# A decoder layer with routed experts: router logits carried as eight extra columns of the residual stream

## The edit

The logits are carried linearly. With the router's weights centred (their mean over the width taken off), a token's logits are its third norm's reciprocal deviation times the centred router applied to the residual, plus the bias. The kernel folds that product into the value weights and the output weights at the start, so that the attention outputs have 264 columns instead of 256; the residual's own eight columns are made from the first norm's input times its deviation (std1). The third norm's output h3, its transposes, its eviction and the logit matmuls are gone; router_logits multiplies the last eight columns by the deviation and adds the bias. To make room, PSUM is dealt out anew (the values now lie in banks 3 and 4, the first half of the queries and of z in bank 4, scores in bank 5), with other waits, the output product is split in two halves, and the order on some engines changes.

```diff
-        ps_v = bank[3][0:T, :].rearrange("t (g d) -> t g d", g=G)
-        ps_s = bank[4][0:T, 0:GT].rearrange("t (g k) -> t g k", g=G)
-        ps_qt = [bank[n][:, 0:GT].rearrange("p (g t) -> p g t", g=G) for n in (5, 0)]
-        ps_z = [bank[n][:, 0:GT].rearrange("p (g t) -> p g t", g=G) for n in (5, 7)]
+        ps_v = psum[0:T, 3:5, VCOL:]
+        ps_s = bank[5][0:T, 0:GT].rearrange("t (g k) -> t g k", g=G)
+        ps_qt = [bank[n][:, 0:GT].rearrange("p (g t) -> p g t", g=G) for n in (4, 0)]
+        ps_z = [bank[n][:, 0:GT].rearrange("p (g t) -> p g t", g=G) for n in (4, 5)]
...
             def first_v(p):
                 wait(pe, d_x1, p)
                 wait(pe, g_h1T, p + 1)
+                if live(p - 1):
+                    wait(pe, a_qt, (p - 1) * HALF + 1)
                 for g in range(G):
                     for c in range(HALF):
-                        m = pe.matmul(ps_v[:, g, c * P:(c + 1) * P], h1T_sum[:, c, g], wself[:, 2, c],
-                                      start=True, stop=True)
+                        m = pe.matmul(ps_v[:, g, c * P:c * P + VW], h1T_sum[:, c, g], wval[:, c],
+                                      start=(c == 0), stop=True, skip_group_check=True)
...
             def cross_z(p, slot):
                 for c in range(HALF):
+                    if c == 1:
+                        wait(pe, d_base, p)
                     for g in range(G):
                         if c == 0:
                             wait(pe, a_xpT, p * G + g + 1)
+                            if live(p + 1):
+                                wait(pe, d_x1, p + 2)
...
-            def cross_out(p):
-                wait(pe, d_z, (p + 1) * HALF)
+            def cross_out(p, c):
+                wait(pe, d_z, p * HALF + c + 1)
...
-            def router_transposes(p):
...
-            def router_logits(p):
...
+            act.wait_ge(pe_wvr, 1)
+            act.activation(wval[:, 0, P:P + E], ps_wvr[:, 0:E], ACT.Copy)
+            act.activation(wval[:, 1, 0:E], ps_wvr[:, E:2 * E], ACT.Copy).then_inc(a_wvr, 1)
...
-                    p = s - 1
-                    if g == 0 and live(p):
-                        norm(p, 2, 1 - k, h3, lambda g: row[:, 1 - k, g, 0:D], a_h3, pe_h3T)
...
+            def residual_logits(p, slot):
+                wait(dve, a_v, p + 1)
+                wait(dve, g_rs[0], p + 1)
+                dve.tensor_tensor(xs[:, slot, :, D:], v[:, :, DX:], std1[:, slot].rearrange("t (g e) -> t g e", e=1
+                                                                                     ).to_broadcast([T, G, E]), ALU.mult
+                                  ).then_inc(d_xr, 1)
...
-            def router_bias(p):
-                wait(dve, pe_lg, p + 1)
-                dve.tensor_tensor(lg[:, :, :], ps_lg,
-                                  wrt[0:T, HALF * E:].rearrange("t (g e) -> t g e", g=G), ALU.add).then_inc(d_lg, 1)
+            def router_logits(p, slot):
+                wait(dve, g_rs[2], p + 1)
+                dve.wait_ge(d_x2, p + 1)
+                for g in range(G):
+                    a = dve.scalar_tensor_tensor(out=lg[:, g], in0=row[:, slot, g, ROW:], scalar=rs[2, slot][:, g:g + 1],
+                                                 in1=rbias[:, g], op0=ALU.mult, op1=ALU.add)
+                a.then_inc(d_lg, 1)
...
                 pool.tensor_tensor(rs[n, slot][:, :], ve[n][:, :], mhalf[0:T, :], ALU.pow).then_inc(g_pow[n], 1)
                 pool.wait_ge(g_pow[n], p + 1)
+                if n == 0:
+                    wait(pool, d_xr, p - 1)
+                    pool.tensor_tensor(std1[:, slot], rs[n, slot][:, :], ve[n][:, :], ALU.mult)
                 pool.tensor_tensor(nm[n, slot][:, :], rs[n, slot][:, :], nmean[n][:, :], ALU.mult
                                    ).then_inc(g_rs[n], 1)
...
                 if live(s):
                     cross_z(s, k)
+                    cross_out(s, 0)
...
                 if live(s + 1):
                     cross_transposes(s + 1)
                 if live(s):
-                    cross_out(s)
+                    cross_out(s, 1)
```

More of the change, by code:

```diff
@@ L35 @@
 BIG = 1e30
-C_RSTD, C_SHIFT, C_PROB, C_ID, ROW = D, D + 1, D + 2, D + 3, D + 4
+C_ID, C_PROB, C_SHIFT, C_RSTD, X0 = range(5)
+ROW = X0 + D
+DX = D + E
+VW = P + 2 * E
+VCOL = 512 - 2 * VW
 NTOK = B * T
@@ L161, in build @@
         nm = {(n, k): sb(f"nm{n}{k}", [T, G]) for n in range(2) for k in range(2)}
+        std1 = sb("std1", [T, 2, G])
         for k in range(2):
@@ L189, in build @@
         eo = sb("eo", [P, RING, D])
-        bank = [stack.enter_context(nc.psum_tensor(f"bank{n}", [P, 512], F32)) for n in range(8)]
+        psum = stack.enter_context(nc.psum_tensor("bank", [P, 8, 512], F32))
+        bank = [psum[:, n] for n in range(8)]
         ps_T = bank[0][:, 0:HALF * GT].rearrange("p (c g t) -> p c g t", c=HALF, g=G)
@@ L202, in build @@
[L202 to L204 removed]
+        ps_v = psum[0:T, 3:5, VCOL:]
+        ps_vals = ps_v.rearrange("t g (c i) -> t g c i", c=HALF)[:, :, :, 0:P]
+        ps_vr = ps_v[:, :, P:P + 2 * E]
+        ps_y = ps_v[:, :, 0:DX]
+        ps_s = bank[5][0:T, 0:GT].rearrange("t (g k) -> t g k", g=G)
@@ L210, in build @@
-        TILE_BANKS = (1, 2, 3, 5, 6, 7, 3)
+        ps_o = psum[0:T, 6:8, VCOL:VCOL + DX]
+        ps_wr, ps_wvr, ps_wor = (bank[7][:, n:n + 2 * E] for n in (0, 2 * E, 4 * E))
+        ps_wvo = psum[:, 6:8, 0:DX]
+        ps_bqk = bank[7][:, DX:DX + HALF]
+        ps_bvo = bank[4][0:T, 0:DX]
+        TILE_BANKS = (1, 2, 3, 4, 6, 7, 3)
         ps_tile = [bank[n] for n in TILE_BANKS]
-        l_ident, l_cst, l_self, l_fold, l_bfold, l_router, l_wexp, l_bexp = (
-            sem(n) for n in ("l_ident", "l_cst", "l_self", "l_fold", "l_bfold", "l_router", "l_wexp", "l_bexp"))
+        l_ident, l_cst, l_self, l_value, l_route, l_fold, l_wout, l_bfold, l_wexp, l_bexp = (
+            sem(n) for n in ("l_ident", "l_cst", "l_self", "l_value", "l_route", "l_fold", "l_wout", "l_bfold", "l_wexp", "l_bexp"))
@@ L220, in build @@
         s_out = [sem(f"s_out{n}") for n in range(RING)]
[L222 to L230, removed]
+        (pe_h1T, pe_q, pe_k, pe_v, pe_s, pe_pT, pe_y, pe_h2T, pe_qt, pe_xs, pe_xpT, pe_z, pe_o,
+         pe_rank, pe_fold, pe_wr, pe_wvr, pe_wor, pe_eT, pe_ey) = (sem(n) for n in (
+            "pe_h1T pe_q pe_k pe_v pe_s pe_pT pe_y pe_h2T pe_qt pe_xs pe_xpT pe_z pe_o "
+            "pe_rank pe_fold pe_wr pe_wvr pe_wor pe_eT pe_ey").split())
@@ L365, in first_scores @@
                 wait(pe, d_min1, p * G)
-                wait(pe, d_lg, p - 2)
+                wait(pe, d_base, p - 2)
                 for g in range(G):
@@ L382, in first_y @@
                 for g in range(G):
-                    m = pe.matmul(ps_y[:, g], p1T[:, g], v[:, g], start=True, stop=True)
+                    m = pe.matmul(ps_y[:, g], p1T[:, g], v[:, g, 0:DX], start=True, stop=True)
                 m.then_inc(pe_y, 1)
@@ L387, in cross_transposes @@
                 wait(pe, a_h2, p + 1)
-                wait(pe, a_h3T, p - 1)
+                if live(p + 1):
+                    wait(pe, d_h1T, p + 2)
+                else:
+                    wait(pe, a_qt, p * HALF)
                 for c in range(HALF):
@@ L429, in cross_z @@
                     m.then_inc(pe_z, 1)
-            def cross_out(p):
-                wait(pe, d_z, (p + 1) * HALF)
+            def cross_out(p, c):
+                wait(pe, d_z, p * HALF + c + 1)
                 for g in range(G):
-                    m = products(ps_o[:, g], [([z[:, c, g] for z in zT], [w[:, c] for w in wvo]) for c in range(HALF)])
-                m.then_inc(pe_o, 1)
-            def router_transposes(p):
[L438 to L446, removed]
-            def router_logits(p):
[L449 to L458, removed]
+                    for i, (x, y) in enumerate(((0, 0), (0, 1), (1, 0))):
+                        m = pe.matmul(ps_o[:, g], zT[x][:, c, g], wvo[y][:, c], start=(c == 0 and i == 0),
+                                      stop=(c == HALF - 1 and i == 2))
+                if c == HALF - 1:
+                    m.then_inc(pe_o, 1)
             def ranks(p):
@@ L467, in ranks, with router_mean, router_of_values, router_of_outputs @@
                 pe.matmul(ps_tot, ones[:, :], oh[:, 1], start=False, stop=True).then_inc(pe_rank, 1)
-            def fold_weights(n):
+            def router_mean():
+                pe.wait_ge(l_route, 16)
+                pe.wait_ge(g_mean, 1)
+                for c in range(HALF):
+                    m = pe.matmul(ps_wr[:, 0:E], mean_of[:, :], wr_in[:, 0, c], start=(c == 0), stop=(c == HALF - 1))
+                m.then_inc(pe_wr, 1)
+            def router_of_values():
+                pe.wait_ge(d_wr, 1)
+                for c in range(HALF):
+                    at = (P + E, E)[c]
+                    m = pe.matmul(ps_wvr[:, c * E:(c + 1) * E], wvalT[:, c], wval[:, c, at:at + E], start=True, stop=True)
+                m.then_inc(pe_wvr, 1)
```

(107 more changed lines are left out.)

116 lines of the change are left out of this document (73 added, 43 removed).

## The computation

```python
def attn(x, w_q, w_k, w_v):              # x: (32, 112, 256), 16 blocks
    xh = x.reshape(Bx, Tx, d, N_HEADS)
    q = jnp.einsum('btqh,qdh->btdh', xh, w_q).reshape(Bx, Tx, Dx)   # k, v likewise
    q, k = _rope(q), _rope(k)
    scores = jnp.einsum('bqd,bkd->bqk', q, k) * gamma
    attn = jax.nn.softmax(jnp.where(causal, scores, -jnp.inf), axis=-1)
    return jnp.einsum('bqt,btd->bqd', attn, v)

def xattn(k, v, q, Wk, Wv, bv, Wq, bq, Wo, bo):
    kp, vp, qp = k @ Wk.T, v @ Wv.T + bv, q @ Wq.T + bq
    probs = jax.nn.softmax(qp @ kp.T * scale, axis=-1)
    return (probs @ vp) @ Wo.T + bo

def ffn(x, router_w, router_b, expert_w, expert_b):
    logits = xt @ router_w.T + router_b               # 8 columns
    probs = jax.nn.softmax(logits, axis=-1)
    idx = jnp.argmax(logits, axis=-1)
    y = (xt @ expert_w[idx].T + expert_b[idx])        # per token
    return y * probs[idx]

x = x + attn(layernorm(x), ...)
x = x + xattn(ctx, ctx, layernorm(x), ...)
x = x + ffn(layernorm(x), ...)
```

## The kernel as it stood

| | before |
|---|---|
| median of 3 runs | 338.97 us |
| span of the profiled execution | 334.8 us |
| PE busy | 297.3 us (89%), 2174 instructions |
| PEld busy | 259.4 us (77%) |
| DVE busy | 230.2 us (69%), 837 instructions |
| ACT busy | 195.8 us (58%), 556 instructions |
| POOL busy | 219.6 us (66%), 414 instructions |
| chain of waits that ended last | PE 31%, POOL 21%, issue 19%, DVE 15%, ACT 5%, DMA 4% |

### One profiled run, no edit

How to read it: one execution, slowest core, us unless ns; L and a number is a source line. 1 busy time by engine, 2 the same in 40 slices (tenths; PEclk the granted TensorE clock), 3 DMA queues, 4 the chain that set the end, 5 groups by cost and what they waited for, 6 DMA issues and landing times.

```text
span 334.8 us, 8196 instructions
## 1 busy us (share of the span) xinstructions
PE 297.3 (89%) x2174; PEld 259.4 (77%) x2175; DVE 230.2 (69%) x837; ACT 195.8 (58%) x556; POOL 219.6 (66%) x414
## 2 busy tenths in 40 slices
PE   0679999999999999999999999999999879698960
PEld 0667879898989889898989898898978657576750
DVE  2446758686878777686868787776775658777770
ACT  2145566748575666667485756666664548276630
POOL 2339466686957777686968677786934427677772
PEclk9999999999999999999999999999999989899995
DMA  7606793443525151533425251515230045466620
GB/s 263 276 1 215 243 421 108 166 135 124 189 79 200 55 186 55 186 80 161 147 108 199 78 190 55 189 56 188 71 146 28 30 111 159 131 198 208 204 89 16
DMA packets 15862, 48.08 MB, mean 144 GB/s; under 512 B 2535, under 2 KB 10855, under 8 KB 13408
## 3 DMA queue, kind: packets, MB, share of 16 engines
q1 hardware_dynamic: 12192, 38.47, 33.3%
q0 software_dynamic: 3504, 8.96, 8.1%
q10 hardware_dynamic: 144, 0.39, 0.3%
HBM read 38.86 MB, written 9.38 MB: 144 GB/s over the span
## 4 chain that ended last, share of the span: by engine, by line
PE 31%; POOL 21%; issue 19%; DVE 15%; ACT 5%; DMA 4%; POOLq 1%; DVEq 1%; SPq 1%; ACTq 0%
PE bank L340 10%; PE bank L503 7%; POOL routed_rows L1094 5%; POOL rs L1059 3%; POOL h1T_sum L1124 3%; PE bank L411 3%; ACT h L603 3%; DVE st L731 3%; POOL row L1059 3%; PE bank L369 2%; POOL nmean L1057 2%; POOL ve L1056 2%; DVE zT_low L750 2%; PE bank L494 2%; DVE row L809 2%
## 5 line engine op out<-in xcount | busy, mean ns | idle before, releaser
L411 PE MATMUL bank<-cx,qt 128*112 128x375 f32 x128 | 45.6, 479 | 0.0
L427 PE MATMUL bank<-xpT,cx 128*128 128x112 f32 x384 | 45.5, 275 | 0.0
L1094 POOL DMA_INDIRECT routed_rows<-row,pos x32 | 32.2, 1005 | 20.1 <-POOL pos L1088 14.2
L1056 POOL TENSOR_SCALAR ve<-mv 112x2 f32<-112x2 f32 x48 | 10.8, 226 | 51.6 <-DVE mv L739 49.4
L427 PEld LDWEIGHTS bank<-xpT,cx 128*128 128x128 f32 x384 | 44.1, 192 | 0.0
L1109 POOL DMA_INDIRECT out<-eo,eid x35 | 34.9, 998 | 12.0 <-issue 7.0
L503 PE MATMUL bank<-wexp,ehT 128*128 x140 | 38.9, 404 | 0.4 <-ACT ehT L629 0.3
L603 ACT ACTIVATE h<-xs,nm,rs 112x256 f32<-112x256 f32 x32 | 17.5, 594 | 25.7 <-POOL nm L1061 25.7
L603 ACT ACTIVATE h<-x,nm,rs 112x256 f32<-112x256 f32 x32 | 17.5, 593 | 25.0 <-POOL nm L1061 25.0
L503 PEld LDWEIGHTS bank<-wexp,ehT 128*128 128x128 f32 x140 | 25.5, 203 | 3.7 <-issue 1.2
L411 PEld LDWEIGHTS bank<-cx,qt 128*112 128x112 f32 x128 | 20.6, 180 | 9.4 <-ACT qt L658 0.3
(11 more groups left out here) (154 smaller groups left out, 925.2 us busy)
## 6 DMA issues: line engine op xcount, KB each, us to landing
cx<-in_ctxs SPq DMA_DIRECT2D x16, 1518.0 KB, 6.4
er_rows<-routed_rows SPq DMA_DIRECT2D x35, 130.0 KB, 2.2
xs<-in_x SPq DMA_DIRECT2D x16, 224.0 KB, 2.6
wexp<-in_w_expert SPq DMA_DIRECT2D x1, 2048.0 KB, 7.7
routed_rows<-padt POOLq DMA_DIRECT2D x2, 520.0 KB, 5.6
wfold<-in_w_fold SPq DMA_DIRECT2D x1, 1024.0 KB, 7.9
bexp<-in_b_expert SPq DMA_DIRECT2D x1, 1024.0 KB, 10.1
cst<-in_consts SPq DMA_DIRECT2D x1, 724.0 KB, 5.5
```

What stands on the lines that cost most here:

```text
L411: m = pe.matmul(ps_xs[g], qt[:, c, g], cx[:, slot, g, NAT + c * S:NAT + (c + 1) * S], start=(c == 0), stop=(c == HALF - 1))
L427: m = pe.matmul(ps_z[c][:, g], cx[:, slot, g, n * D + c * P:n * D + (c + 1) * P], xpT[:, g, n], start=(n == 0), stop=(n == ST - 1))
L1094: pool.indirect_dma_start(out=scratch, out_offset=bass.IndirectOffsetOnAxis(ap=pos[:, slot, g:g + 1].bitcast(U32), axis=0), in_=row[:, slo ...
```

## A guess before measuring

The prediction took a loop through VectorE, GpSimd, ScalarE's query eviction and the values, beside TensorE, to hold the step; 338.97 + 2.5 (loop) + 2 (start) - 2 (end) = 341.5 us, range 332 to 347.

## On the chip

Change in run time: +4.9%.

The changed kernel takes 355.57 us (median of 4 runs, 353.49 to 357.64); the kernel before, timed beside it, 338.92 us. The ratio is 1.0486, 95% interval 1.0433 to 1.0539: slower by 16.7 us.

A forecast was written before the change was run, and what follows sets the result against it.

The forecast's parts named there:

- TensorE's saving would be lost in front of the values: Steady steps: about 1.1 us a step saved on TensorE turns into a wait for the first query eviction before the values.
- the loop grows by 0.15 us a step: Steady loop through VectorE, GpSimd and ScalarE: std1 and sixteen value columns add 0.15 us a step, 2 to 3 us in all.
- the start costs 2 us: Ahead of the loop: ScalarE's first norm waits for a router fold, about +2 us.
- the end gains 2 us: At the end: the last router chain loses a norm, transposes and an eviction, about -2 us, partly hidden by expert tiles.
- The other side: Steady steps: query eviction moves up with TensorE, most of 1.1 us a step is kept, about 326 us; faster had 0.29.

## Looking back

### Why the prediction was right on the direction and wrong on the size

The prediction was 341.5 us, with a range of 332 to 347, and gave slower a chance of 0.57; 355.6 us was measured.

**Main cause.** The change made the kernel 16.7 us slower, though TensorE has less to do. The values were moved into a PSUM bank that they share with the first half of the queries, so the value matmuls must wait for the query eviction. That closes a loop from VectorE's statistics of x1 (the residual behind self attention) through GpSimd's norms and rotation, ScalarE's norm and query eviction, the values and the scores back to the statistics, and the loop, not TensorE, sets the step (the work on two sequences). With the queries moved to a free bank, so that this wait went, the kernel took 342.1 us instead of 355.6, and the step fell from 16.1 to 15.2 us. The wait alone, added to the kernel before, gave 339.4 us against 338.4, a difference within its interval. So the loss needs both: the wait, and what else the change did to the loop. Of the latter, one part is shown by a run, VectorE's later means (349.5 us with them put right, below); the rest is read from the trace.

**That TensorE's saving would be lost in front of the values: right; the saving itself was counted too large.** TensorE's matmuls waited for the query eviction in 13 steps, 10.3 us in all, 0.8 us a step. The prediction took 1.1 us a step for the transposes and the logits, less 0.15 us for wider operands. With the wait, the late means and a wait at the start all undone, TensorE was busy 145.8 of 150 us in the steady part, against 148.8 in the kernel before; with steps of 15.2 and 15.3 us that is about 14.8 us a step instead of 15.2, so 0.4 us less (0.7 us by the weight loads, 126.9 and 133.1 us of the 150). These are estimates from busy times, in which matmuls overlap.

**That the loop grows by 0.15 us a step: the step that failed.** The mechanism was right, the term was mis-sized: the loop grew by 0.83 us, 13.2 us over fifteen steps instead of 2 to 3. What the prediction priced came true: std1, a small GpSimd operation ahead of the first norm's shift, cost 0.15 us, and GpSimd started its second norm 0.14 us earlier. It left out two things. First, the logits on VectorE stand ahead of the means that GpSimd waits for, and they took 0.94 us instead of the 0.17 us of the addition before them. GpSimd's pause after the rotation grew from 0.08 to 0.54 us; with the means put ahead of the logits it was 0.09 us and the step 15.7 us, a time of 349.5 us. Second, the way from the values to the next statistics, in which it named sixteen wider columns but gave them no price, grew from 6.12 to 6.44 us. Of that, 0.20 us lie between the first value matmul and the first score matmul (0.87 and 1.07 us); the wait without the wider values makes it 0.97 us, the wider values without the wait 0.98, so each costs about 0.1. The other 0.12 us are open. A smaller part, 0.08 us, lies between the shift and ScalarE's norm.

**That the start costs 2 us: too small.** It cost 6.8 us in the profiled execution. The router's fold ahead of the first norm did take its 2 us. Not seen was that the bias fold, in the same bank as the folded output weights, had to wait for that bank to be read: 2.65 us of pause, in which TensorE did nothing, followed by a granted clock of 0.50 (the lower level, 1.2 GHz) from 33 to 37 us and of 0.66 on average between 30 and 40 us, where it was 1.00 before. With the bias in another bank the first queries came 3.6 us earlier, the clock in that stretch was 1.00, and the time was 352.3 us; how much of this is the pause and how much the clock isn't shown.

**That the end gains 2 us: wrong.** From the last query eviction to the end it was 74.9 us before and 75.2 after. The last router chain did get shorter: its logits start 15.5 us after the last query eviction instead of 20.9. But TensorE's rank matmuls, done 0.7 us after the routing's last operation begins, then wait for VectorE: in its changed order it works on four expert tiles first, and takes the ranks up 3.9 us after that operation begins, where it was 1.1. The scatter of the last rows starts 25.1 us after that eviction, 25.0 before, so the gain is gone there. This is read from the traces; no run changed that order alone.

**The other side, that the eviction would move up and the time be 326 us: not seen in any run.** With the wait, the late means and the bias wait all undone, the time was 337.8 us, a ratio of 0.9996 to the kernel before. So with these three side effects taken out the change is neutral: TensorE executes 2002 matmul instructions instead of 2174, but the step stayed at 15.2 us. In that kernel the queries wait for a low part (the rest that VectorE makes of their float32 input) that stands behind the routing. But with that part put first, and TensorE's ranks behind the queries, the time was 345.9 us: the ranks, the scatter that needs them, and then GpSimd's second norm came late. What holds the step at 15.2 us is open; TensorE itself, busy 97% of the time there, is not ruled out.

### What to carry to other kernels

When the busiest engine loses work, ask first how much slack the loops through the other engines have: here the step got longer, and with the side effects undone it stayed the same. Write down such a loop from one mark to the same mark in the next step, and price every operation that a change adds to any engine on it, in the neighbourhood where it will run: here a small VectorE operation with two SBUF inputs took 0.81 us beside a busy GpSimd and 0.22 us without it. When PSUM is dealt out anew, look at each new pair of tenants of a bank: in these kernels a write to columns that nobody reads still waits for the eviction of the others.

On that last point the Trainium skill, in "PSUM — Partial Sum Buffer", section "PSUM bank collisions raise a hardware error", has the rule to guard PSUM by bank and quadrant and not by address; every kernel here keeps such waits, so no run shows what happens without them, only that one of them was worth 13.5 us.

### What the runs showed that was not expected

How long GpSimd holds up a VectorE operation depends on where the two meet. The logits' first operation starts at 162.64, within the first of the two operations that make the rotated keys and 0.16 us before that one ends; it ends 0.02 us behind the second, 0.81 us later. With the means put first it starts as the second begins, and lasts 0.66 us. But in the run with the low part put first, the routing's last operation starts together with the first of two GpSimd additions (x1b), takes 0.78 us instead of 0.17, and ends 0.04 us behind that first addition, although the second has already begun. Where it starts 0.1 us ahead of the additions it takes 0.17 us. So a held operation is not always passed over for GpSimd's next one, and the runs don't show what decides it; which operation is hit follows from the order on both engines.
